# A two-layer graph network with a delta-rule recurrence: 64-token inverses, row-tiled state reads, masks, statistics and add tables moved

**Trace summary.** How to read it: one execution, slowest core, us unless ns; L and a number is a source line. 1 busy time by engine, 2 the same in 40 slices (tenths; PEclk the granted TensorE clock), 3 DMA queues, 4 the chain that set the end, 5 groups by cost and what they waited for, 6 DMA issues and landing times. The chain is left out here.

```text
span 7402.4 us, 131902 instructions
## 1 busy us (share of the span) xinstructions
PE 6586.6 (89%) x40274; PEld 4023.2 (54%) x40274; DVE 4079.0 (55%) x11181; ACT 2223.1 (30%) x3918; POOL 2587.7 (35%) x1762
## 2 busy tenths in 40 slices
PE   4888999999965599989999877789999999997999
PEld 2443444444422255544444555478888888885444
DVE  3665444444333244457666655556666666665665
ACT  1332111111101111111111444445555555553221
POOL 3442000000046200002222378676666757212432
PEclk8998999999987799989999999999999999998999
DMA  8666222222146555535555777755555564545664
GB/s 214 151 145 147 82 83 73 78 87 75 39 101 121 118 145 152 152 117 187 175 173 175 262 252 241 249 135 150 146 142 152 137 162 124 151 124 134 189 176 131
DMA packets 816915, 1082.43 MB, mean 146 GB/s; under 512 B 440605, under 2 KB 486565, under 8 KB 814182
## 3 DMA queue, kind: packets, MB, share of 16 engines
q1 hardware_dynamic: 598278, 761.97, 36.4%
q0 software_dynamic: 214864, 296.68, 15.6%
q10 hardware_dynamic: 3600, 22.06, 1.0%
HBM read 594.77 MB, written 484.87 MB: 146 GB/s over the span
## 5 line engine op out<-in xcount | busy, mean ns | idle before, releaser
L2278 DVE SCALAR_TENSOR_TENSOR c_S<-c_S,kg_total,c_sg 64x64 f32<-64x64 f32 x2560 | 717.2, 280 | 449.6 <-PE c_sg L2163 399.8
L1534 PE MATMUL e_proj<-e_w,e_feat 128*125 128x512 f32 x1920 | 829.2, 595 | 32.3 <-DMA e_feat<-h3T 17.0
L1534 PEld LDWEIGHTS e_proj<-e_w,e_feat 128*125 128x125 f32 x1920 | 362.0, 189 | 498.2 <-issue 482.0
L1926 POOL TENSOR_TENSOR kg_inverse<-kg_inverse,kg_tmp 128x480 f32<-128x480 f32 (+30 forms) x248 | 489.4, 1973 | 36.5 <-issue 15.6
L1924 POOL TENSOR_TENSOR kg_tmp<-kg_blocks,kg_inverse 128x480 f32<-128x480 f32 (+30 forms) x248 | 458.2, 1848 | 59.6 <-issue 37.4
L1571 POOL DMA_INDIRECT rows<-e_row,e_ix x160 | 225.7, 1411 | 601.3 <-DVEq L1622 501.5
L813 POOL DMA_DIRECT2D table<-k_zero x21 | 16.0, 761 | 1127.9 <-PE b_turned L824 1127.9
L2152 PE MATMUL c_us<-c_S,c_wq 128*128 128x128 f32 x2560 | 401.9, 292 | 6.7 <-DVE c_S L2278 1.3
L2175 PE MATMUL c_yb<-c_X,c_td 128*128 128x128 f32 x2560 | 330.7, 283 | 66.4 <-ACT c_td L2225 46.4
L593 PE MATMUL n_total<-n_gath,n_eq 125*125 125x512 f32 x400 | 216.4, 705 | 187.9 <-DVEq L557 153.9
L838 PE MATMUL b_acc<-bw_wdown,b_hid 128*125 128x512 f32 x800 | 358.9, 595 | 0.0
(11 more groups left out here) (367 smaller groups left out, 12540.3 us busy)
## 6 DMA issues: line engine op xcount, KB each, us to landing
f_comp<-rows SPq DMA_DIRECT2D x160, 516.0 KB
c_comp<-rows SPq DMA_DIRECT2D x160, 516.0 KB
bk<-f_pk SPq DMA_DIRECT2D x160, 256.0 KB
aq<-f_pq SPq DMA_DIRECT2D x160, 256.0 KB
c_X<-rows SPq DMA_DIRECT2D x160, 256.0 KB
c_qk<-aq SPq DMA_DIRECT2D x160, 256.0 KB
orows<-c_O SPq DMA_DIRECT2D x320, 128.0 KB, 2.4
table<-k_zero ACTq DMA_DIRECT2D x1, 21546.0 KB
```

The costliest lines, as they stand in the source:

```text
L1534: m = pe.matmul(proj[g % 2][j][:], feat[u][:, k, g * R:(g + 1) * R], wt[:, j, k, :], start=(k == 0), stop=(k == KC - 1))
L1926: eng.tensor_tensor(r[:, 0:m, h0:h1, m:32], r[:, 0:m, h0:h1, m:32], t, ALU.subtract)
L2278: mm = dve.scalar_tensor_tensor(S[1 - s][h, p, v, :], S[s][h, p, v, :], g.total[h, bass.ds(r * 8 + s * 4 + p, 1)], sg[h, s, p, :], ALU.mul ...
```

**Old kernel.**

| | value |
|---|---|
| time, median of 3 runs | 7410.38 us (7404.06 to 7414.06) |
| the profiled execution's own time, and its span | 7404.23 us, 7402.4 us |
| busy share of the span: PE, DVE, ACT, POOL | 89%, 55%, 30%, 35% |
| mean granted TensorE clock | 0.949 |
| `node_sums`: first and last a_total matmul start | 56.2 and 683.0 us, 20 sets |
| `edge_sums`: first and last n_total matmul start | 2113.1 and 2482.8 us, 20 sets |
| `second_gnn`: first and last d_acc matmul start | 2557.3 and 3220.5 us, 20 sets of nodes |
| `chunk_products`: first and last f_kq product start | 4140.0 and 4800.6 us, 160 chunks |
| `recur`: first and last c_us matmul start | 4848.3 and 6765.7 us, 160 chunks |

**Computes.**

```python
x = x + _L0_gnn_ref(_layernorm(x), src, dst, deg, ...)   # segment_sum of gathered rows, two projections
x = x + _L0_ffn_ref(_layernorm(x), ...)                  # 2 shared experts, top 2 of 8
x = x + _L1_gnn_ref(_layernorm(x), edge_index, ...)      # h + segment_sum(h[send], rec), two-layer MLP
x = x + _L1_ffn_ref(_layernorm(x), ...)
...
def step(S, x):                                          # the heart of _L1_ffn_ref, one token
    qt, kt, vt, bt, gt = x
    S = S * jnp.exp(gt)[..., None, None]
    kv = jnp.einsum('bhk,ebhkv->ebhv', kt, S)
    delta = (vt[None] - kv) * bt[..., None]
    S = S + kt[None, :, :, :, None] * delta[..., None, :]
    ot = jnp.einsum('bhk,ebhkv->ebhv', qt * scale, S)
    return (S, ot)
```

**Change tried.**

- `recur`: the off-diagonal 32x32 block of each 64-token inverse is made one chunk ahead and written into `td`: transpose the diagonal inverses (`turn`), 16 matmuls on 32x32 tiles (`below`), a copy, 16 more (`close`), a copy. Over X there is then one product with `td` where there were three.
- `recur`: the state read is 16 matmuls of 64 rows each (two row tiles), into two PSUM banks, where it was 8 of 128 rows. S is [128, 4, 64] without zero blocks, and its advance is 4 VectorE instructions over 128 partitions a half, where it was 8 over 64.
- `recur`: the decayed keys `kd` are made by VectorE, at the end of its step, where GpSimd made them. The blocks `ad` are loaded by 8 DMAs a chunk, where it was 2.
- `chunk_products`: the mask over `dec` is done by VectorE; GpSimd does only the inverses of the first 32 chunks, in one go.
- `node_sums`: x is held in 4 buffers, the layernorm statistics of the nodes are made 2 sets ahead, and ScalarE normalises the nodes before the gathered rows.
- `edge_sums`: even and odd sets add into two tables, and no set waits for the adds of the one before; `first_layer` zeroes both tables, and `second_gnn` loads both and sums them on VectorE.

```diff
 # node_sums
-                    if more:
-                        node(ni, nb)
-                        place(ni, nb, again)
-                    out(q, u, 2)
-                    out(q, u, 3)
+                    if more:
+                        place(*later(1), again)
+                    out(q, b, 2)
+                    out(q, b, 3)
                     dve.drain().then_inc(y_ready, 1)
+                    if most:
+                        node(*later(2))
...
+                        node(q + 1, (b + 1) % AB)
                         norm(q + 1, (b + 1) % AB)
-                        node(q + 1, (b + 1) % 2)
                         turn(q + 1)
 # edge_sums
-                    if earlier is not None:
-                        hold(pool, K, added[1 - p], earlier * V4 * 16)
...
-                        pool.indirect_dma_start(table, ...
+                        pool.indirect_dma_start(tables[p], ...
 # first_layer
-                    pool.dma_start(ztab[:, bass.ds(i * 4, 4), :], ...
+                    for t in range(2):
+                        pool.dma_start(ztabs[t][:, bass.ds(i * 4, 4), :], ...
 # second_gnn
+                    dve.wait_ge(o_in[u], (i + 1) * 32)
+                    for g in range(G):
+                        dve.tensor_tensor(agg[u][:, g, :], agg[u][:, g, :], odd[u][:, g, :], ALU.add)
+                    dve.drain()
 # chunk_products, VectorE
-                        dve.wait_ge(dec_cut, c)
+                        dve.wait_ge(dec_ready, c + 2)
+                        dve.tensor_tensor(dec[d][:], dec[d][:], g.steps[:].unsqueeze(1).to_broadcast([128, H, SUB]), ALU.mult)
+                        dve.drain()
                         dve.wait_ge(out_free, c)
                         dve.wait_ge(kfull, c + 2)
 # recur, SyncE
-                    for s in range(2):
-                        r = slice(SUB * s, SUB * s + 32)
-                        sp.dma_start(ad[u][r, :, SUB * s + 32:SUB * s + 64], ...
+                    for e in range(4):
+                        for s in range(2):
+                            sp.dma_start(ad[u][32 * e:32 * e + 32, :, s, :], ...
 # recur, TensorE
+                def turn(i, u):
+                    pe.wait_ge(t_in[u], (i + 1) * 16)
+                    for g4 in range(2):
+                        mm = pe.transpose(mb[:, g4 * 128:(g4 + 1) * 128], tt[u][:, 4 * g4:4 * g4 + 4, :].rearrange("p h i -> p (h i)"), K.ident[:])
+                    mm.then_inc(turned, 1)
+                def below(i, u, k):
...
+                    for g4 in range(2):
+                        for s in range(2):
+                            for e in range(4):
+                                r = slice(32 * e, 32 * e + 32)
+                                mm = pe.matmul(apart[second[s], e, g4, :], ad[u][r, g4, s, :], turned_t[r, g4, s, :], start=True, stop=True, tile_position=(32 * e, SUB * s + 32))
+                    mm.then_inc(crossfull, 1)
+                def close(u, k):
+                    hold(pe, K, cross_ready, k + 1)
+                    for h in range(H):
+                        for s in range(2):
+                            mm = pe.matmul(low[first[s], h, :], cross[second[s], h, :], tt[u][second[s], h, :], start=True, stop=True, tile_position=(SUB * s + 32, SUB * s))
+                    mm.then_inc(lowfull, 1)
...
-                            mm = pe.matmul(us[:, p * 128:(p + 1) * 128], wq[w][:, p, 2 * s:2 * s + 2, :].rearrange("p a i -> p (a i)"),
-                                           S[s][:, p].rearrange("p a d -> p (a d)"), start=True, stop=True)
+                            for v in range(2):
+                                mm = pe.matmul(us[:, v, p * DK:(p + 1) * DK], wq[w][halfs[v], p, 2 * s:2 * s + 2, :].rearrange("p a i -> p (a i)"),
+                                               S[s][halfs[v], p], start=True, stop=True)
...
                     if b:
                         write(0)
-                    if m:
-                        ... (8 matmuls zb <- ad, y)
+                    if more:
+                        pe.wait_ge(td_ready, n + 1)
+                        turn(i + u, w)
+                    if m:
+                        ... (the transposes of the queries, qw, moved up)
                     if b:
                         read(1)
-                    if m:
-                        ... (transposes of the queries; 8 matmuls yb <- td, z)
+                    if more:
+                        ...
+                        below(i + u, w, n + 1)
+                    if m:
+                        ... (the transposes of uw, moved up)
                     if b:
                         write(1)
+                    if more:
+                        close(w, n + 1)
 # recur, VectorE
-                            for v in range(2):
-                                h = halfs[v]
-                                mm = dve.scalar_tensor_tensor(S[1 - s][h, p, v, :], S[s][h, p, v, :], g.total[h, bass.ds(r * 8 + s * 4 + p, 1)], sg[h, s, p, :],
-                                                              ALU.mult, ALU.add)
-                            mm.then_inc(sready, 1)
+                            dve.scalar_tensor_tensor(S[1 - s][:, p, :], S[s][:, p, :], g.total[:, bass.ds(r * 8 + s * 4 + p, 1)], sg[:, s, p, :],
+                                                     ALU.mult, ALU.add).then_inc(sready, 1)
...
+                    if m:
+                        dve.wait_ge(c_in[u], (i + 1) * 16)
+                        dve.tensor_tensor(kd[u][:], heads(comp[u][:, 0:D]), wide(g.rest[:, bass.ds(n, 1), :]), ALU.mult).then_inc(kd_ready, 1)
```

More of the change, by code:

```diff
@@ L175, in node_sums @@
         w1 = P.sb("w1", [128, KC, D])
-        xin = [P.sb(f"xin{u}", [R, G, D]) for u in range(2)]
+        xin = [P.sb(f"xin{b}", [R, G, D]) for b in range(AB)]
         xn, feat = P.sb("xn", [R, G, D]), P.sb("feat", [128, KC, GR])
@@ L334, in place, with out, step @@
                     dve.drain().then_inc(idx_ready, 1)
-                def out(q, u, g):
+                def out(q, b, g):
                     dve.wait_ge(afull, q * G + g + 1)
[L338 to L342, removed]
+                    dve.tensor_tensor(xin[b][:, g, :], acc[g % 2][0:R, :], xin[b][:, g, :], ALU.add).then_inc(afree, 1)
+                def step(i, b, again, more, most):
+                    q = i * AB + b
+                    later = lambda k: (i, b + k) if b + k < AB else (i + 1, b + k - AB)
                     if more:
-                        compare(ni, nb)
-                    out(q, u, 0)
-                    out(q, u, 1)
+                        compare(*later(1))
+                    out(q, b, 0)
+                    out(q, b, 1)
                     if more:
-                        node(ni, nb)
-                        place(ni, nb, again)
-                    out(q, u, 2)
-                    out(q, u, 3)
+                        place(*later(1), again)
+                    out(q, b, 2)
+                    out(q, b, 3)
                     dve.drain().then_inc(y_ready, 1)
+                    if most:
+                        node(*later(2))
                 node(0, 0)
+                node(0, 1)
                 compare(0, 0)
@@ L407, in _ @@
                 act.wait_ge(wld, 16)
-                for u in range(2):
-                    act.wait_ge(x_in[u], 32)
+                for b in range(AB):
+                    act.wait_ge(x_in[b], 32)
                 act.dma_start(table.rearrange("(p t) w -> p (t w)", p=128).rearrange("p (n c) -> p n c", c=3 * W),
@@ L456, in _, with edge_sums @@
                     step(NB - 1, b, True, b + 1 < AB)
-def edge_sums(nc, K, E, src, dst, dstrows, rows, table):
+def edge_sums(nc, K, E, src, dst, dstrows, rows, tables):
     AB = 4
@@ L665, in early_second, with first_layer @@
     return E
-def first_layer(nc, K, E, y, table, w, x2, h2, table1):
+def first_layer(nc, K, E, y, table, w, x2, h2, tables1):
     with ExitStack() as ctx:
@@ L808, in _ @@
                 pool.tensor_tensor(bias1[:], bias1[:], bias2[:], ALU.add).then_inc(wready, 1)
-                ztab = table1.rearrange("(p t) d -> p t d", p=128)
+                ztabs = [t.rearrange("(p t) d -> p t d", p=128) for t in tables1]
                 ZT = NT // 128 // 4
@@ L1056, with second_gnn @@
 NL = E4 + 2 * H
-def second_gnn(nc, K, E, h2, table, x2, w, x3, h3T, logits):
+def second_gnn(nc, K, E, h2, tables, x2, w, x3, h3T, logits):
     with ExitStack() as ctx:
@@ L1068, in second_gnn @@
         wld, h_in, x_in = E.wld, E.h_in, E.x_in
-        agg = [P.sb(f"agg{u}", [R, G, D]) for u in range(2)]
+        agg, odd = ([P.sb(f"{n}{u}", [R, G, D]) for u in range(2)] for n in ("agg", "odd"))
         x3n, h3n = P.sb("x3n", [R, G, D]), P.sb("h3n", [R, G, D])
@@ L1086, in second_gnn @@
         hrows, xrows, x3rows = (a.rearrange("(n r) d -> r n d", r=R) for a in (h2, x2, x3))
-        trows = table[0:N, :].rearrange("(n r) d -> r n d", r=R)
```

(105 more changed lines are left out.)

108 lines of the change are left out of this document (52 added, 56 removed).

**Estimate beforehand.** In the sweep TensorE and VectorE still alternate along the recurrence, VectorE no longer bounding, with GpSimd over 9 us in some chunks. 415 + 75 + 50 + 65 - 10 = 595 us gave 6,820 us, range 6,690 to 6,980.

**Effect.** Run time went down by 2.7%.

The changed kernel takes 7212.75 us (median of 4 runs, 7208.45 to 7218.72); the ratio to the kernel before is 0.9733, 95% interval 0.9716 to 0.975. The forecast was 6,820 us, so the way was right and two thirds of the gain did not come. The profiled execution has a span of 7210.8 us, 191.6 us less than before.

| stage | before, us | after, us | forecast change | change |
|---|---|---|---|---|
| `node_sums` | 626.8 | 548.0 | -75 | -79 |
| `edge_sums` | 369.7 | 310.0 | -50 | -60 |
| `second_gnn` | 663.2 | 663.3 | +10 (with zeroing) | 0 |
| `chunk_products` | 660.6 | 661.3 | -65 | +1 |
| `recur`, the sweep | 1917.4 | 1866.1 | -415 | -51 |

A forecast was written before the change was run, and what follows sets the result against it.

The forecast's parts named there:

- with zeroing: Summing the two tables on VectorE and zeroing the second: off the path in stages TensorE fills, 10 us back.
- its largest term: The sweep: from 12.0 us a chunk to 9.4 us, 2.6 us less, 415 us in all.
- the way to be slower: Sweep: 8 small loads crowd the SyncE queue, 12.8 us a chunk, 125 us lost, about 7,500 us; slower 0.03.
- The account of TensorE's work: Sweep: with products removed, cheaper state reads and small matmuls added, TensorE falls to about 8.6 us a chunk.
- The added transposes and small matmuls: Sweep: two transposes and 32 tiny matmuls added on TensorE, estimated at 1.4 us.
- the state reads: Sweep: half the columns per matmul on two row tiles, from 2.5 us a chunk to 1.5 us.
- GpSimd's longest inverse steps and keys: Sweep: they take over 9 us in some chunks; 9.4 us a chunk was taken.
- The late keys: Sweep: VectorE gains them at about 0.7 us, its 7.9 us a chunk still falling to about 6.4 us.
- moving the mask to VectorE: Chunk products: 0.7 us more on VectorE, a chunk falls from 4.1 to about 3.7 us, 65 us gained.
- The small terms: Outside the sweep: node sums 75 us, edge sums 50 us, chunk products 65 us, and 10 us back for the second table.
- statistics two sets ahead: Node sums: TensorE waits 155.6 us for the normalised nodes; about 75 us should return.
- no wait of a set for the adds of the one before: Edge sums: the index chain waits 223.2 us for table adds; 50 us taken, GpSimd being busy two thirds of the stage.

**Why the prediction was wrong in size and right in direction.**

**The main cause.** The change gave 200 us and not 590 because in the sweep, its largest term, it filled the SyncE queue, and GpSimd's inverses stood as a second limit close behind. Each chunk's cross blocks are now loaded by 8 small DMAs instead of 2, and issuing them takes 3.95 us of the queue where it took 1.0 to 1.6 us. The queue also stands 2.8 us a chunk until the stores that it has just issued have landed. One turn of it is 11.3 to 11.6 us, and so is about a chunk of the sweep (11.7 us), although TensorE's own work had shrunk to 8.7 us. With the landing wait put one chunk later, and nothing else changed, the sweep took 1686 us instead of 1866 us and the kernel 7030.89 us instead of 7212.75 us. With 4 DMAs in place of 8, and the wait as it was, the sweep took 1733 us and the kernel 7081.66 us. So the queue held 180 of the 364 us that were missing in the sweep; the second cause below, lifted after it, held nearly all of the rest.

**The step that failed in the sweep: which resource is next.** The prediction took 12.0 us a chunk, took 4.0 us of matmuls and half of VectorE's state advances away, and put the new pace at 9.4 us, a gain of 415 us; 51 us came. It treated the crowded SyncE queue as the way to be slower, with no price in the sum. The trace of before had the price: in 133 chunks the queue waited 458.5 us for TensorE, 3.4 us of slack in each. A TensorE that is 3 us faster eats that slack, and the 8 loads in place of 2 need another 2.4 to 3.0 us. All but this slack, 8.6 of the 12.0 us a chunk, was the queue's own issues and landing waits; after, they made the whole turn of 11.3 to 11.6 us. The Trainium skill, page "DMA: Bandwidth & Descriptors", section "Anatomy of one DMA — SWDGE (gpsimd) path", says that any wait on a semaphore happens on the issuing sequencer, not in the DMA engines; the trace agrees, since the loads behind the landing wait were issued only after it.

**The account of TensorE's work came out right partly by luck.** With 4 DMAs for the cross blocks, the landing wait one chunk later, and GpSimd done with its inverses, a chunk took 8.9 us, of which TensorE was busy 8.7; the prediction had said 8.6. The added transposes and small matmuls took 1.5 us (1.4 forecast). But the state reads took 2.3 us and not 1.5, after 2.5 before, so the two row tiles saved little. Two things made up for it: the prediction subtracted from the period of 12.0 us and not from TensorE's busy 11.5 us, and its terms as given add up to 8.4 and not 8.6 us.

**The second cause, GpSimd beside VectorE, was undersized.** The prediction noted that GpSimd's longest inverse steps and keys take over 9 us in some chunks and folded this into 9.4 us. With both edits of the queue (4 DMAs, and the landing wait one chunk later), chunks took about 11 us while GpSimd inverted blocks. With GpSimd's inverses of chunks 32 to 159 left out besides (their results are then zeros), the sweep fell from 1688 us to 1514 us and the kernel from 7041 us to 6859 us. Without the edits of the queue these inverses hardly showed: the changed kernel took 11.4 us a chunk behind them and 11.9 us beside them. The late keys, priced at 0.7 us on VectorE, took 1773 ns beside GpSimd's inverses and 692 ns without. Their place is a side matter, though: with them back on GpSimd the sweep fell by 24 us only, and the run does not settle whether it was a gain. How much of the 174 us is GpSimd's own time and how much the slower VectorE stays open.

**The clock followed the waits.** The granted TensorE clock in the sweep fell from 1.00 to 0.80-0.89, a mix of 2.4 GHz and 1.2 GHz, and 16 state reads behind a 1.9 us wait took 1.97 us instead of 1.11 us. So this wait of TensorE cost more than its length. With both edits of the queue the same kinds of matmuls ran at 1.00 in the stretch without inverses. The prediction had no term for this. How much of the sweep's time the clock cost is not shown. It was not the pace alone: with the keys back on GpSimd the clock from 4900 to 6100 us was 0.93 instead of 0.87, and 112 chunks were done there instead of 110.

**The chunk products: the mechanism was half seen.** GpSimd was the fullest engine there and VectorE waited for its mask, both true, and 65 us were expected from moving the mask to VectorE. The stage took 661.3 us after 660.6 us. The mask took 1365 ns on VectorE while GpSimd worked at the inverses of the first 32 chunks, and 684 ns when GpSimd was idle; the prediction had priced it at 0.7 us throughout. With those inverses held back until behind the products, the mask took 696 ns and the products 582.8 us. So the 79 us were there and were given back by running both engines side by side. The slower masks are 46 us of VectorE's time in the stage. The Trainium skill, page "SBUF — State Buffer", section "SBUF: two separate sides", says that VectorE and GpSimd share one port pair as an exclusive lock, which a VectorE operation with two SBUF inputs needs against a GpSimd operation that reads SBUF; by it the key products `pk`, which read one input from PSUM, should not slow. The trace agrees: 419 ns in both stretches. Not every product with two SBUF inputs was slow, though: one that follows right behind a small copy on VectorE took 702 ns beside the inverses and 684 ns without, while that copy took 434 ns instead of 172.

**The small terms together came a little above the forecast.** The chunk products began 144 us earlier, for 115 us forecast up to there. Node sums: 79 us less between their first and last matmul for 75 forecast (statistics two sets ahead), but VectorE now makes the statistics of two sets of nodes before the first edges, and the first sums start 18.6 us later: 60 us net. Edge sums: 60 us for 50 (no wait of a set for the adds of the one before), and 20.6 us more in the pause behind them, for which the prediction had no term. The second table costs nothing that shows: `second_gnn` took 663.3 us after 663.2.

**What to carry to other kernels.**

Before an engine is made faster, list what every sequencer does in one period of the loop, the DMA queues included: issues, and waits for landings. A queue's waits for the engine that is about to become faster are its slack, and when they are gone the queue sets the pace. Count new DMAs by their issue time and not by bytes, and let a queue wait for a store only when the buffer is needed, not right behind the issue. When work moves from GpSimd to VectorE but GpSimd stays busy, price it at its duration beside a working GpSimd. And when one limit is lifted, look how near the next one stands: here the same queue edits gave 2.5 us a chunk where GpSimd was idle and 1.0 us where it was not.

**What the runs showed of the hardware that I had not expected.**

- Issue time on the SyncE queue depends on the DMA's shape: 8 loads of 8 KB took 3.95 us (0.49 us each), 4 of twice the size and with all 128 partitions took 2.96 us (0.74 us each).
- A VectorE product of two SBUF tiles, 128x512 f32, took 1365 ns beside GpSimd's inverses and 684 ns alone, a factor of 2.0; the keys took 1773 ns against 692 ns, a factor of 2.6. Products with one input in PSUM kept 419 ns. GpSimd was slowed as well: one step of its inverses (128x312) took 0.97 us beside VectorE's products and 0.77 us with VectorE idle.
- Over 100 us of the sweep the granted clock was 0.84 with TensorE 91% busy by the profile, and 1.00 at 97% busy in the kernel with both edits of the queue, with the same kinds of matmuls.
